# A three-stage megakernel: the orders of all engines and the PSUM banks laid out anew

### What is the reference?

```python
x = x + retention(layernorm(x), ctx)      # a: 16 heads, xpos, decay mask, group norm per head, silu gate
x = x + rwkv_ffn(layernorm(x))            # b: r * (relu(xk @ W_k.T)**2 @ W_v.T), token shift
x = x + attention(layernorm(x), ctx, mask)  # c: 16 heads, softmax
x = x + swiglu_ffn(layernorm(x))          # d: hidden 768, gate, up, down
```

### What was edited?

No call is taken away or added. The loop is cut at another place: the projections and transposes of block a for the next group, and block b of the present one, now stand at the end of a pass instead of the head of the next; the end of block c moves from the pass of d into the one before. Within the pass, the lists of the five engines are ordered differently, and the items are dealt out anew to the eight banks. A few waits move inside a function (the wait for the output bank comes before the one for the scores). ScalarE's split of the context no longer waits for the values' projection, which now precedes the transpose it waits for. The diff of the banks, of SyncE and of TensorE follows; the lists of VectorE, ScalarE and GpSimd are reordered in the same way.

```diff
@@ -52,17 +52,17 @@
 
 
 BANK_ITEMS = {
-    "bank0": [["a_score1", 0], ["a_score5", 0], ["rough3", 1], ["hidden2", 2], ["c_score2", 1], ["c_o0", 1], ["c_v", 0]],
-    "bank1": [["c_o_T1", 2], ["q_T", 0], ["a_score2", 0], ["a_o", 0], ["rough4", 1], ["hidden4", 2], ["c_score5", 1]],
-    "bank2": [["v", 0], ["c_x_T", 1], ["hidden1", 2], ["a_o_T", 0], ["rough6", 1], ["c_score0", 1], ["hidden5", 2],
-        ["c_o_T0", 1]],
-    "bank3": [["c_y_T", 2], ["mix", 1], ["a_score3", 0], ["c_q", 1], ["rough5", 1], ["c_score3", 1], ["c_score6", 1],
-        ["ctx_T", -1]],
-    "bank4": [["k", 0], ["x3_T", 2], ["a_score7", 0], ["rough1", 1], ["max_T", 1], ["a_y_T", 0], ["c_score4", 1],
-        ["x1_T", 0], ["c_o1", 1]],
-    "bank5": [["key", 1], ["gate", 0], ["hidden0", 2], ["c_k", 0], ["c_score1", 1], ["a_out", 0], ["x_T", -1]],
-    "bank6": [["c_out", 2], ["k_T", 0], ["a_score6", 0], ["rough0", 1], ["rough7", 1], ["d_acc", 2]],
-    "bank7": [["q", 0], ["recept", 1], ["a_score0", 0], ["a_score4", 0], ["rough2", 1], ["hidden3", 2], ["c_score7", 1]],
+    "bank0": [["gate", 0], ["rough1", 1], ["rough6", 1], ["max_T", 1], ["hidden5", 2], ["c_score7", 1], ["q", -1]],
+    "bank1": [["a_score4", 0], ["rough0", 1], ["hidden3", 2], ["a_out", 0], ["c_o_T0", 1], ["c_y_T", 1], ["v", -1]],
+    "bank2": [["a_score2", 0], ["a_o", 0], ["a_o_T", 0], ["rough5", 1], ["hidden4", 2], ["c_score5", 1], ["x1_T", 0],
+        ["c_o_T1", 1], ["recept", 0]],
+    "bank3": [["a_score1", 0], ["a_score6", 0], ["rough3", 1], ["rough4", 1], ["c_score1", 1], ["a_y_T", 0], ["c_score4", 1]],
+    "bank4": [["a_score0", 0], ["a_score7", 0], ["hidden2", 2], ["c_score3", 1], ["c_o0", 1], ["c_v", 0]],
+    "bank5": [["a_score3", 0], ["c_x_T", 1], ["hidden1", 2], ["rough7", 1], ["c_score2", 1], ["c_score6", 1], ["ctx_T", -1],
+        ["c_out", 1], ["mix", 0]],
+    "bank6": [["x3_T", 2], ["a_score5", 0], ["d_acc", 2], ["key", 0], ["k_T", -1]],
+    "bank7": [["hidden0", 2], ["c_q", 1], ["rough2", 1], ["c_k", 0], ["c_score0", 1], ["x_T", -1], ["c_o1", 1], ["k", -1],
+        ["q_T", -1]],
 }
 
 def later(it):
@@ -340,11 +340,14 @@
             def body(k):
 
                 n = group(k + 1)
+                u = group(k)
                 i = group(k - 2)
                 if n is not None:
+                    load_ctx(n)
+                if u is not None:
+                    mask(u)
+                if n is not None:
                     load_x(n)
-                    load_ctx(n)
-                    mask(n)
                 if i is not None:
                     store(i)
 
...
@@ -576,11 +578,12 @@
 
             def a_attend(u, s):
 
+                if s == 0:
+                    if r.reused(u, "a_o"):
+                        pe.wait_ge(*r.free(u, "a_o"))
                 for g in range(4):
                     pe.wait_ge(*r.read(u, f"a_score{4 * s + g}"))
                 if s == 0:
-                    if r.reused(u, "a_o"):
-                        pe.wait_ge(*r.free(u, "a_o"))
                     pe.wait_ge(*r.read(u, "v"))
                 o = r.bank("a_o")
                 for c in range(NC):
@@ -778,12 +781,12 @@
 
             def c_attend(j, s):
 
+                if r.reused(j, f"c_o{s}"):
+                    pe.wait_ge(*r.free(j, f"c_o{s}"))
                 for g in range(4):
                     pe.wait_ge(*r.read(j, f"c_score{4 * s + g}"))
                 if s == 0:
                     pe.wait_ge(*r.read(j, "c_v"))
-                if r.reused(j, f"c_o{s}"):
-                    pe.wait_ge(*r.free(j, f"c_o{s}"))
                 o = r.bank(f"c_o{s}")[:].rearrange("p (a q) -> p a q", a=QUADS)
                 for quad in range(QUADS):
                     for k in range(4):
@@ -870,48 +873,24 @@
                 u = group(k)
                 j = group(k - 1)
                 i = group(k - 2)
-                if u is not None:
-                    a_q(u)
-                if i is not None:
-                    c_o_T(i, 1)
-                if u is not None:
-                    a_q_lo(u)
-                if j is not None:
-                    b_key(j)
-                if i is not None:
-                    c_y_T(i)
-                if j is not None:
-                    b_key_lo(j)
-                if u is not None:
-                    a_k(u)
-                    a_k_lo(u)
-                if i is not None:
-                    c_out(i)
-                    c_out_lo(i)
-                if u is not None:
-                    a_q_T(u)
-                if j is not None:
-                    b_recept(j)
-                    b_recept_lo(j)
-                    b_mix(j)
+                if j is not None:
                     b_mix_lo(j)
                 if u is not None:
+                    a_v_lo(u)
                     a_gate(u)
-                    a_k_T(u)
-                    a_v(u)
-                    a_v_lo(u)
                 if i is not None:
                     x3_T(i)
                 if u is not None:
+                    a_scores(u, 0)
                     a_gate_lo(u)
-                    a_scores(u, 0)
                 if i is not None:
                     d_hidden(i, 0)
                     d_hidden_lo(i, 0)
+                if u is not None:
+                    a_scores(u, 1)
                 if j is not None:
                     c_x_T(j)
                 if u is not None:
-                    a_scores(u, 1)
                     a_attend(u, 0)
                 if j is not None:
                     c_q(j)
@@ -926,71 +905,96 @@
                     pe.wait_ge(dve_const, NDVE_CONST)
                 if j is not None:
                     c_rough(j, 0)
-                if u is not None:
-                    c_k(u)
+                if i is not None:
+                    d_down(i, 0)
+                if u is not None:
                     a_o_T(u)
-                if i is not None:
-                    d_hidden(i, 3)
-                if u is not None:
-                    c_k_lo(u)
-                if j is not None:
-                    c_rough(j, 1)
                 if i is not None:
                     d_hidden(i, 2)
                     d_hidden_lo(i, 2)
-                    d_down(i, 0)
+                if j is not None:
+                    c_rough(j, 1)
+                if i is not None:
                     d_down_lo(i, 0)
+                    d_hidden(i, 3)
+                if u is not None:
+                    c_k(u)
+                if i is not None:
                     d_down(i, 1)
+                if u is not None:
+                    c_k_lo(u)
+                if i is not None:
                     d_hidden_lo(i, 3)
+                    d_down_lo(i, 1)
                     d_hidden(i, 4)
                 if j is not None:
                     c_max_T(j)
                 if i is not None:
-                    d_down_lo(i, 1)
+                    d_hidden_lo(i, 4)
                 if j is not None:
                     c_scores(j, 0)
                     c_less_max(j, 0)
                 if i is not None:
-                    d_hidden_lo(i, 4)
+                    d_hidden(i, 5)
+                    d_hidden_lo(i, 5)
+                if u is not None:
+                    a_y_T(u)
+                if i is not None:
                     d_down(i, 2)
-                if u is not None:
-                    a_y_T(u)
-                if i is not None:
-                    d_hidden(i, 5)
                     d_down_lo(i, 2)
+                    d_down(i, 3)
                 if u is not None:
                     a_out(u)
                     a_out_lo(u)
                 if i is not None:
-                    d_hidden_lo(i, 5)
+                    d_down_lo(i, 3)
                 if j is not None:
                     c_attend(j, 0)
                     c_scores(j, 1)
                     c_less_max(j, 1)
-                if i is not None:
-                    d_down(i, 3)
-                    d_down_lo(i, 3)
+                    c_o_T(j, 0)
                 if n is not None:
                     x_T(n)
                 if i is not None:
                     d_down(i, 4)
-                if j is not None:
-                    c_o_T(j, 0)
-                if i is not None:
                     d_down_lo(i, 4)
+                    d_down(i, 5)
+                if u is not None:
+                    c_v(u)
+                    x1_T(u)
+                if i is not None:
+                    d_down_lo(i, 5)
+                if j is not None:
+                    c_attend(j, 1)
                 if n is not None:
                     ctx_T(n)
-                if i is not None:
-                    d_down(i, 5)
-                if u is not None:
-                    x1_T(u)
-                if i is not None:
-                    d_down_lo(i, 5)
-                if u is not None:
-                    c_v(u)
+                    a_q(n)
+                if j is not None:
+                    c_o_T(j, 1)
+                if n is not None:
```

(283 more changed lines are left out.)

### What did one profiled run look like?

The page is one execution under the profiler, slowest core; times in us unless marked ns, Lnnn a source line. Parts: engine busy times, 40 slices in busy tenths (PEclk is TensorE's granted clock), DMA queues, the critical chain, the costliest instruction groups (busy, mean ns, idle before and its releaser), DMA issues.

```text
span 1584.9 us, 51563 instructions
## 1 busy us (share of the span) xinstructions
PE 1515.3 (96%) x18178; PEld 1408.6 (89%) x18178; DVE 1289.4 (81%) x2745; ACT 946.1 (60%) x1811; POOL 951.9 (60%) x1642
## 2 busy tenths in 40 slices
PE   5689999999999999999999999999999999999986
PEld 4579999999999999999999999999999999999976
DVE  6668888888888888888888888888888888888852
ACT  4356665666656566666566665656666656666542
POOL 3545666666566666566666656666656666765642
PEclk8789999999999999999999999999999999999988
DMA  6000000000000000000000000000000000000000
GB/s 217 1 15 22 13 20 20 20 7 20 20 13 20 20 7 20 20 13 20 20 20 7 20 20 13 20 20 9 18 20 13 20 20 20 7 20 20 2 8 14
DMA packets 29500, 33.20 MB, mean 21 GB/s; under 512 B 2272, under 2 KB 27168, under 8 KB 29344
## 3 DMA queue, kind: packets, MB, share of 16 engines
q1 hardware_dynamic: 29472, 32.81, 6.3%
HBM read 24.42 MB, written 8.39 MB: 21 GB/s over the span
## 4 chain that ended last, share of the span: by engine, by line
PE 76%; POOL 9%; DVE 6%; ACT 4%; issue 3%; DMA 1%; POOLq 1%; SPq 1%; DVEq 0%; ACTq 0%
PE bank L428 18%; PE bank L412 13%; PE bank L435 9%; PE bank L445 8%; PE bank L419 5%; PE bank L791 4%; PE bank L590 4%; PE bank L855 3%; PE bank L459 3%; DVE ab_t L1425 2%; POOL gn_sq L1762 2%; PE bank L863 2%; PE bank L480 2%; POOL gn_var L1760 2%; POOL gn_rstd L1764 2%
## 5 line engine op out<-in xcount | busy, mean ns | idle before, releaser
L1771 POOL TENSOR_TENSOR h_lo<-cd_t,h_hi 128x256 fp32r<-128x256 f32 x192 | 152.9, 805 | 216.9 <-ACT h_hi L1162 216.9
L1147 ACT ACTIVATE cd_p<-bank,kcols 128x512 f32<-128x512 f32 x256 | 188.9, 779 | 19.7 <-PE bank L773 19.7
L1404 DVE TENSOR_TENSOR ab_p<-bank,decay 128x512 f32<-128x512 f32 x256 | 158.6, 681 | 20.7 <-PE bank L590 20.3
L1475 DVE TENSOR_REDUCE mx<-bank 128x4 f32<-128x512 f32 x256 | 158.9, 683 | 15.1 <-PE bank L731 12.2
L412 PE MATMUL bank<-cd_x_hi,d_gate_hi 128*128 128x256 f32 x384 | 112.6, 315 | 3.1 <-ACT cd_x_hi L1022 1.6
L1507 DVE SCALAR_TENSOR_TENSOR cd_t<-cd_t,bank 128x256 f32<-128x256 f32 x192 | 79.8, 416 | 39.8 <-ACT cd_t L1155 36.5
L1155 ACT ACTIVATE cd_t<-bank 128x256 f32<-128x256 f32 x192 | 72.9, 380 | 62.1 <-PE bank L419 62.0
L855 PE MATMUL bank<-d_down_hi,h_hi 128*128 128x256 f32 x384 | 108.2, 304 | 0.5 <-ACT h_hi L1162 0.5
L412 PE MATMUL bank<-cd_x_hi,d_up_lo 128*128 128x256 f32 x384 | 101.3, 285 | 0.0
L412 PE MATMUL bank<-cd_x_hi,d_up_hi 128*128 128x256 f32 x384 | 101.1, 283 | 0.0
L412 PE MATMUL bank<-cd_x_hi,d_gate_lo 128*128 128x256 f32 x384 | 100.8, 284 | 0.0
(11 more groups left out here) (273 smaller groups left out, 5609.6 us busy)
## 6 DMA issues: line engine op xcount, KB each, us to landing
xin<-in_x SPq DMA_DIRECT2D x32, 256.0 KB, 2.7
cin<-in_ctx SPq DMA_DIRECT2D x32, 256.0 KB, 2.9
out_x<-cd_xb SPq DMA_DIRECT2D x32, 256.0 KB, 2.2
decay<-in_decay SPq DMA_DIRECT2D x1, 1024.0 KB, 7.9
d_gate_landed<-in_d_gate SPq DMA_DIRECT2D x1, 768.0 KB, 6.9
d_up_landed<-in_d_up SPq DMA_DIRECT2D x1, 768.0 KB, 8.3
d_down_landed<-in_d_down SPq DMA_DIRECT2D x1, 768.0 KB, 9.7
bias<-in_bias SPq DMA_DIRECT2D x1, 512.0 KB, 8.9
```

The source lines that it names most:

```text
L1147: act.activation(flat(CD.p[:, g]), bank[:], ACT.Exp, bias=kcols[:, s, 1:2], scale=kcols[:, s, 0:1]).then_inc(r.drained(f"c_score{4 * s + g ...
L1404: dve.tensor_tensor(AB.p[:, g].rearrange("k c a q -> k c (a q)"), bank[:].rearrange("k (c n) -> k c n", c=NC), decay[:].rearrange("k (c h) ...
L1475: dve.tensor_reduce(mx[:].rearrange("q (c g) s a -> q g s c a", g=4)[:, g, s], bank[:].rearrange("q (c a k) -> q c a k", c=NC, a=2), AX_X, ...
L1771: pool.tensor_tensor(h_lo[:, i % 2, :], CD.t1[:, half_], raw(h_hi[:, i % 2, :]), ALU.subtract).then_inc(S["d_h_lo"].sem, 1)
```

### How long did it take before?

| | |
|---|---|
| median of the runs | 1583.71 us |
| profiled execution, its own time / its span | 1586.83 / 1584.9 us |
| TensorE (PE) busy | 1515.3 us, 96% |
| VectorE (DVE) busy | 1289.4 us, 81% |
| ScalarE (ACT) busy | 946.1 us, 60% |
| GpSimd (POOL) busy | 951.9 us, 60% |
| granted TensorE clock, mean | 0.978 |
| chain that ended last, by engine | PE 76%, POOL 9%, DVE 6%, ACT 4%, issue 3% |

### What was expected?

The prediction took TensorE to bound the loop; minus 0.30 us for a vanished wait and plus 0.20 us for an extra exit gave minus 0.10 us a pass, minus 3 us over 29 passes, hence 1581 us, range 1572 to 1592.

### Did it help?

The edit cost 0.81% of the run time.

The new kernel took 1596.97 us (median of 4 runs, 1594.89 to 1597.82) where the one before took 1583.56 us beside it: 1.0081 times as long (95% interval 1.0063 to 1.0098), slower by 13.4 us. Ratios are taken over the fast runs, so they can differ by up to 0.001 from the quotient of the two medians. The forecast was 1581 us, with 1572 to 1592 as the range.

The account below looks back on a forecast made before the run.

Parts of the forecast that it names:

- TensorE bounds the loop: Whole loop: TensorE is busy for 675.67 of 680 us and idles only 0.30 us in a pass of 46.77 us.
- the calls in fill and drain keep their sequence: Filling and draining the pipeline: calls keep nearly the same sequence, only cut elsewhere, so nothing is counted for them.
- The wait for the gated output's transpose vanishes: Block a: 68 wide products instead of 56 precede this transpose, giving the chain 1.4 us more; minus 0.30 us a pass.
- One more exit from tiled work: TensorE leaves tiled work eight times a pass instead of seven, between a's second scores and first values: plus 0.20 us.
- The sum is minus 0.10 us a pass: Each pass: minus 0.30 us for the wait and plus 0.20 us for the exit; minus 3 us over 29 passes.
- the second values product of c: Block c: it follows its scores after some 4 us instead of 5.6; a 0.4 us wait a pass would give 1592 us.
- block b's chain: Block b: its chain has half a microsecond less; a wait of 0.4 us a pass would end near 1592 us.

### Why was the prediction wrong?

The main cause of the slowdown: in the new order TensorE transposes the rotated queries of the next group so late that VectorE, which works its list in order, idles 1.21 us a pass for ScalarE's high part of them and then works without a pause. Only 6.4 us into this stretch are the two decay products done that free two banks for the second scores of block a. TensorE stands still ahead of these scores once a pass, at a price of 0.68 us. With this transpose alone moved 0.95 us earlier the new kernel took 1577.14 us, 0.9946 of the kernel before beside it, instead of 1.0081; with one 0.66 us subtraction of VectorE left out instead, and TensorE's list untouched, it took 0.9943 of it.

Point by point:

- *TensorE bounds the loop, and the calls in fill and drain keep their sequence, so only the pass counts.* Right that only the pass counts: it grew from 46.77 to 47.24 us, and 29 times 0.47 us are 13.6 us, where 13.4 us were lost. That TensorE bounds the loop held for the kernel before; in the new one VectorE's stretch sets the pass, as either way of ending it sooner shortened the pass to some 46.6 us.
- *The wait for the gated output's transpose vanishes, since 12 more wide products stand ahead of it.* Right in mechanism: no such wait is left in the loop. Its size was too small. The forecast took the idle time, 0.30 us; but the four transposes behind the wait also took 0.63 us where they take 0.44 without one, so the stop was worth about 0.49 us.
- *One more exit from tiled work (scores and products of values) costs 0.20 us a pass.* Only in part. The price came from eight wide products behind tiled work, but the new exit leads into four transposes. In the kernel before, with just the transpose of block c's input moved behind the second scores, that exit showed as 0.15 us (0.59 instead of 0.44). But the pass grew by 0.37 us, because the move also took away what TensorE did while the banks of those scores came free. The same move is in the change, and was counted as an exit only. The Trainium skill, in "TensorEngine Tiling (Array Packing)", section "Key Properties", says that a change of the tiling mode drains TensorE. The 0.59 us agree.
- *The sum is minus 0.10 us a pass.* This is the step that failed: it holds no term for a new wait at the second scores of block a, which cost 0.68 us a pass, nor for a smaller one at block a's output projection, some 0.20 us by the starts of its products. The forecast counted TensorE's list for the waits it would lose and followed two chains into new ones (the second values product of c, block b's chain); neither opened. It did not follow VectorE's list through the seam of two passes. Before, VectorE began the low queries 8.24 us ahead of the second scores and had pauses of 0.23 and 0.55 us to spare up to the decay products; now it begins them 6.49 us ahead, the stop included, and has no pause left.

The balance of a pass by the runs: 46.77 us, less about 0.49 for the old stop, plus 0.68 for the new one (47.24 against 46.56 with the transpose moved), leaves some 0.28 us that the new order costs in itself. The rows account for most of this: 0.15 us for the exit and some 0.20 us for the stop at block a's output projection, less 0.05 us each for two exits that led into wide products and now lead into transposes. That is 0.25 us. No run moved the stop at the output projection, so its cause, ScalarE's late gated output, is read from the starts and not shown by an experiment.

Without the new stop at the scores the change would have been a gain of half a per cent (with the transpose moved, 1577.14 us beside 1586.67). The pass got shorter by 0.21 us, not by the 0.10 us forecast, because the old stop was worth more than its idle time. These 0.21 us in 29 passes are 6.1 of the 9.5 us gained; the rest lies outside the full passes or in the spread of the runs, and was not taken apart.

The new stop, too, is larger than it looks: the waits show 0.53 us a pass, taking it away saved 0.68. The Trainium skill, in "Perfetto Trace Analysis", section "Tensor Engine Instruction (MATMUL, LD_WEIGHTS)", says that the end of a matmul in a profile is an estimate from its size and the memory's delay. The rows agree: products that start 0.12 us apart are shown as 0.28 us long, so part of a stop is hidden behind the last one's shown end.

### What carries over to other kernels?

When the order of a saturated engine changes, walk the lists of the other engines too, from their last idle moment to each point where they hand a buffer back: a producer moved by one microsecond costs nothing while its consumer has pauses behind it, and nearly its full length once that stretch has none (two transposes 0.48 us later cost 0.46 us a pass here). A call that fills the time until a buffer comes free is cover, not only work; when it moves, look at what it covered. Size a stop of TensorE by the starts of its matmuls or by the length of a pass, not by the idle time shown.

### What did the runs show that was not expected?

A stop of 0.30 us shown was worth about 0.49 us, one of 0.53 us shown was worth 0.68 us, and one of some 0.20 us was not shown as a wait at all. Leaving tiled work into four transposes cost 0.15 us, into eight wide products 0.20 us. And a pass of TensorE without any wait shown (gaps of 0.03 us in 1360 us) was reached with VectorE busy for 85% of the same stretch (1157.87 of 1360 us): at that load, the place of one transpose in TensorE's list was worth 0.68 us a pass.
